# Constants loaded through ScalarE's queue, w1 directly behind the first x

**Trace summary.** The page is one execution under the profiler, slowest core; times in us unless marked ns, Lnnn a source line. Parts: engine busy times, 40 slices in busy tenths (PEclk is TensorE's granted clock), DMA queues, the critical chain, the costliest instruction groups (busy, mean ns, idle before and its releaser), DMA issues.

```text
span 1289.5 us, 24600 instructions; the slowest of 8 cores (1276.4 to 1289.5 us)
## 1 busy us (share of the span) xinstructions
PE 1110.8 (86%) x7994; PEld 767.6 (60%) x7994; DVE 973.1 (75%) x1710; ACT 745.0 (58%) x1209; POOL 141.6 (11%) x382
## 2 busy tenths in 40 slices
PE   0136656589999999999999999999999999999987
PEld 0124545466666767676666666676767676766433
DVE  3866566787978787878878696978787877868873
ACT  1258979856564747564656556464746565544730
POOL 0001502020202020110201020202020110000000
PEclk9997889789999999999999999999999999999999
DMA  8837814501010101010111101010101000000102
GB/s 246 266 144 255 298 60 164 170 12 66 34 66 34 51 17 66 34 66 34 66 34 34 67 33 67 33 67 24 51 26 67 34 34 34 34 34 34 66 34 82
DMA packets 23453, 97.92 MB, mean 76 GB/s; under 512 B 2848, under 2 KB 5536, under 8 KB 17952
## 3 DMA queue, kind: packets, MB, share of 16 engines
q1 hardware_dynamic: 23328, 96.35, 21.8%
HBM read 79.56 MB, written 16.78 MB: 75 GB/s over the span
## 4 chain that ended last, share of the span: by engine, by line
PE 55%; DVE 21%; issue 11%; DMA 5%; ACT 5%; SPq 1%; DVEq 1%; POOL 0%; ACTq 0%; POOLq 0%
PE psE L381 12%; PE psF L381 12%; PE psA L342 11%; PE psB L342 10%; DVE sb_bst L569 3%; DMA sb_raw<-w2r 3%; DVE sb_yv L674 3%; DVE sb_h L657 2%; DMA sb_raw<-w1r 2%; PE psC L367 2%; PE psD L367 2%; DVE sb_h L725 2%; DVE sb_cols L584 2%; DVE sb_acc L690 2%; ACT sb_raw L855 1%
## 5 line engine op out<-in xcount | busy, mean ns | idle before, releaser
L381 PE MATMUL psE<-sb_w2q,sb_h 128*128 128x512 fp8e4 x1024 | 388.5, 379 | 9.6 <-ACT sb_g L969 5.9
L381 PE MATMUL psF<-sb_w2q,sb_h 128*128 128x512 fp8e4 x1024 | 388.3, 379 | 0.0
L342 PE MATMUL psB<-sb_xqT,sb_w1q 128*128 128x256 bf16 x2048 | 252.8, 278 | 19.7 <-DVE sb_w1q L547 15.8
L342 PE MATMUL psA<-sb_xqT,sb_w1q 128*128 128x256 bf16 x2048 | 253.4, 278 | 12.7 <-DVE sb_w1q L547 10.7
L342 PEld LDWEIGHTS psB<-sb_xqT,sb_w1q 128*128 128x128 fp8e4 x2048 | 203.5, 100 | 71.5 <-issue 21.9
L342 PEld LDWEIGHTS psA<-sb_xqT,sb_w1q 128*128 128x128 fp8e4 x2048 | 203.8, 100 | 64.9 <-issue 14.9
L381 PEld LDWEIGHTS psE<-sb_w2q,sb_h 128*128 128x128 f16 x1024 | 100.1, 98 | 111.9 <-issue 15.1
L725 DVE TENSOR_TENSOR sb_h<-sb_h,sb_rb 128x1024 int16<-128x1024 f16 x128 | 156.0, 1219 | 5.6 <-ACT sb_rb L855 3.5
L381 PEld LDWEIGHTS psF<-sb_w2q,sb_h 128*128 128x128 f16 x1024 | 100.2, 98 | 98.5 <-issue 0.3
L914 ACT ACTIVATE sb_h<-psC,sb_convb 128x256 f16<-128x256 f32 x144 | 60.3, 470 | 137.5 <-PE psC L367 137.1
L914 ACT ACTIVATE sb_h<-psD,sb_convb 128x256 f16<-128x256 f32 x144 | 60.3, 470 | 137.0 <-PE psD L367 136.8
(11 more groups left out here) (133 smaller groups left out, 1226.3 us busy)
## 6 DMA issues: line engine op xcount, KB each, us to landing
sb_raw<-w2r SPq DMA_DIRECT2D x26, 1024.0 KB, 6.9
sb_xin<-x SPq DMA_DIRECT2D x16, 1024.0 KB, 5.3
sb_raw<-w1r SPq DMA_DIRECT2D x16, 1024.0 KB, 16.4
sb_xres<-x SPq DMA_DIRECT2D x32, 512.0 KB, 4.1
out<-sb_g SPq DMA_DIRECT2D x32, 512.0 KB, 2.9
sb_basis_f<-basis SPq DMA_DIRECT2D x1, 512.0 KB, 8.7
sb_basisT_f<-basisT SPq DMA_DIRECT2D x1, 512.0 KB, 8.6
sb_coef_f<-qc SPq DMA_DIRECT2D x1, 128.0 KB, 3.4
```

The lines of the kernel that those rows point to most:

```text
L342: mm = t.matmul(out=psAB[m % 2][:, cc * 256:(cc + 1) * 256], lhsT=w1q[:, 2 * m + cc, dk, :], rhs=xqT[p % 2][:, dk, :], start=(dk == 0), st ...
L381: mm = t.matmul(out=bank[:, 0:512], lhsT=ring[i % 3][:, c, 2 + tl * 128: 130 + tl * 128], rhs=w2q[:, c, o:o + 512], start=(c == 0), stop=( ...
```

**Timings so far.**

| what | value |
|---|---|
| time, median of 3 | 1291.84 us |
| the profiled execution: time, span of its slowest core | 1291.08 us, 1289.5 us |
| spans of the 8 cores | 1276.4 to 1289.5 us |
| PE / DVE / ACT / POOL busy, of the span | 86% / 75% / 58% / 11% |
| hardware DMA queue | 96.35 MB, 21.8% of 16 engines' span |
| packets in all; under 512 B; under 2 KB | 23453; 2848; 5536 |
| a load of x (one group), of a w1 block | 1024 KB each |
| basis and basisT, each | 512 KB |
| each of the four coefficient matrices | 128 KB |
| eyef, onem, mmat, emat, qrow, each | 64 KB |
| convw, convb; se, dlogit, oscale | 48, 16; 0.5 KB each |

**Reference program.**

```python
xn = layernorm(x)                                  # x: 16 x 2048 x 1024, f32
# linear attention with decay, rank 128
q_w, k_w, v_w, o_w = (basis @ c.T for c in (qc, kc, vc, oc))
scores = (xn @ q_w) @ (xn @ k_w).T                 # weighted by decay**(diff-1), diff > 0
s = (scores * decay_weights) @ (xn @ v_w) @ o_w.T * out_scale
# feed-forward, activations quantized to 8 bits, weights to -1, 0, 1
h = bit_linear(xn, w1)                             # w1: 4096 x 1024, scale = 1/mean|w1|
h = silu(depthwise_conv1d(h, conv_w, conv_b))      # 3 taps along the sequence
out = x + s * silu(bit_linear(h, w2))              # w2: 1024 x 4096, scale = 1/mean|w2|
```

**Patch.** ScalarE issues the sixteen constants at the start of its own program, and SyncE no longer does. SyncE issues x of group 0 and then the blocks of w1 at once; the load of x of group 1, with its wait, stands ahead of block 8 instead of ahead of block 5. The waits of blocks 10 and 15 stay.

```diff
 def sync_program(y):
             y.dma_start(out=dst, in_=src).then_inc(S["xl"], 16)
-        consts = [
-            (basis_f[:, :, :], din["basis"].rearrange("(c p) n -> p c n", p=128)),
-            (basisT_f[:, :], din["basisT"]),
...
-        assert len(consts) == 16
-        for dst, src in consts:
-            y.dma_start(out=dst, in_=src,
-                        allow_slow_non_contiguous=True).then_inc(S["const"], 16)
         for j in range(16):
-            if j == 5:
+            if j == 8:
                 load_x(y, 1)
             if j == 10:
                 y.wait_ge(S["cst"], 2)
...
 def scalar_program(s):
+        consts = [
+            (basis_f[:, :, :], din["basis"].rearrange("(c p) n -> p c n", p=128)),
+            (basisT_f[:, :], din["basisT"]),
+            (eyef[:, :], din["eyef"]), (onem[:, :], din["onem"]),
+            (mmat[:, :], din["mmat"]), (dtmask[:, :], din["emat"]),
+            (qrow[:, :], din["qrow"]), (convw[:, :], din["convw"]),
+            (convb[:, :], din["convb"]), (col(SE), din["se"]),
+            (col(DLG), din["dlogit"][0:1].partition_broadcast(128)),
+            (col(OSC), din["oscale"][0:1].partition_broadcast(128)),
+        ] + [(coef_f[:, k, :, :],
+              din[nm].rearrange("(c p) n -> p c n", p=128))
+             for k, nm in enumerate(("qc", "kc", "vc", "oc"))]
+        assert len(consts) == 16
+        for dst, src in consts:
+            s.dma_start(out=dst, in_=src,
+                        allow_slow_non_contiguous=True).then_inc(S["const"], 16)
         s.wait_ge(S["const"], 16 * 16)
```

**Estimate beforehand.** The prediction took the first 81 us as the bound, with compute engines waiting for the constants. Constants 15.4 us later, less 3.1 us of removed waits, put the sums 12.3 us later: 1304 us, range 1290 to 1308.

**Effect.** Slower: a run takes 1.8% more time than it did.

The kernel after takes 1317.02 us (median of 4, 1316.68 to 1317.39) against 1291.87 us of the kernel before on the same chip: a ratio of 1.0183, 95% interval 1.0167 to 1.02. It is 25.2 us slower; 1304 us were predicted.

The account below looks back on a forecast made before the run.

Parts of the forecast that it names:

- the alternation piece by piece: Transfer engines alternate between the queues by piece or transfer, so constants finish only when most of w1 is through; slower: 0.72.
- a shift of the constants: Later work is chained to the first 81 us, so later constants should delay the end nearly one for one.
- they land at 34 us, 15.4 us later: Landing of the constants, competing with x and eight blocks of w1: 11.3 MB at 325 GB/s, about 35 us.
- their issue takes 12 us either way: Issue of the constants: 12 us on either queue, so they still land near 18.5 us if queues share by bytes.
- The sum for the loss: Constants 15.4 us later, less 3.1 us of waits: sums over w1 end 12.3 us later, kernel at 1304 us.
- the 3.1 us less: VectorE's two waits for w1 amid its sums, 2.34 and 0.72 us, go with eight blocks queued early.
- the wait for block 15: VectorE's last wait for w1, 2.31 us, stays because block 15 still waits for the normalization of group 1.
- strongest way to the other side: Queues share by bytes, constants land near 18.5 us, 3.1 us are gained: 1288.8 us; chance of faster 0.2.

**Why the prediction was half right: the way, not the size.**

**The main cause, shown.** The change makes the kernel 25.2 us slower (1291.87 to 1317.02 us) because the constants land at 45.04 instead of 18.58 us, and all compute engines start behind them. They land late because the transfer engines take packets from the two loaded queues in turn: from 15 to 20 us SyncE's queue moved 211 packets with 1.56 MB and ScalarE's 212 with 0.11 MB, rows of 8 KB against pieces of mostly 512 B. While its loads were starved, ScalarE could not issue the next ones: the last of the sixteen was issued at 40.78 us, before at 13.11, and landed 4.2 us later. With w1 held until the constants had landed, they came at 17.20 us from the same ScalarE queue and the kernel took 1294.2 us, level with the 1293.68 us of the kernel before on that chip. With w1 in pieces of 1 KB, at the same bytes and order, they came at 32.13 us and the kernel took 1304.94 us.

**Right: constants starved by big rows, and a shift that reaches the end.** The prediction named the alternation piece by piece as one way to a loss and gave slower a chance of 0.72. It also said that a shift of the constants would pass almost one for one: 26.5 us at the constants, 23.4 us at the last sum over w1, 25.6 us in the span of the slowest core.

**Wrong: the term "they land at 34 us, 15.4 us later".** It measured 45.04 us, 26.5 us later, and these 11 us explain most of the 13 us by which 1304 us fell short. The term took the time at which all 11.3 MB would be through at the 325 GB/s of full queues, and let the constants end with w1. (The constants' 1,857 KB leave out one of the five 64 KB loads; their sizes add up to 1,921.5 KB, which changes the term by only 0.2 us.) But by packets x and eight blocks are few: 1,424 (a load of 1 MB counts 16 beyond its rows, which carry next to no data; 272 for x and 8 x 144), and the constants are 3,712. Turn for turn, w1 is nearly through when little over a third of the constants has gone: by 34 us, 1,300 packets of SyncE's queue and 1,273 of ScalarE's. The other 2,439 took another 11 us. At the 2,766 packets in 10 us that a run with five instead of eight blocks ahead showed they would take about 9 us, an estimate; the rest is a gap, as from 37 to 40 us ScalarE's queue moved only 174, and the first coefficient matrix was issued only at 39.25 us. That run, otherwise as the kernel after, repeats the pattern: with three blocks fewer in the way the constants landed at 35.09 us, and the kernel took 1309.24 us. To count the packets on both sides first would have shown that most of the constants were still to come when w1 ran out.

**Also missed: the issue stalls with the transfers.** The prediction's case for a gain rested on "their issue takes 12 us either way". The sum for the loss had no term for the issue at all. ScalarE's queue took until 42.1 us to accept the sixteen loads, and one of 0.5 KB held it for 11.00 us; with w1 held back the same load took 0.73 us and the last was accepted at 13.7 us. The coefficient matrices stand last in the list, so this delay falls on them in full: the last of them was issued 27.7 us later than before, and the constants landed 26.5 us later. It is the same cause seen from the issuing side, and the prediction took the issue as unchanged.

**Right beside late constants, but no gain by itself: the 3.1 us less.** The sum subtracted the 2.34 and 0.72 us that VectorE waited for w1 in the middle of its sums. In the kernel after the last sum is indeed only 23.4 us late where the constants are 26.5 us late, and the eight early blocks are the reason. From the landing of the constants to the last sum the eight cores took 60.6 to 63.1 us before and 59.1 to 60.4 us after; with the constants likewise on ScalarE's queue, but x of group 1 back ahead of block 5, they took 61.7 to 65.1 us, and VectorE waited 3.85 us for block 5 on the slowest core. That it comes to 3.1 us to the tenth is luck (on the mean of the eight cores it is 2.2 us): the wait for block 15, which the prediction left as it was, grew from 2.31 to 3.12 us, and a third wait of 0.31 us went as well. Where the constants land in time there is no gain: with them left on SyncE and only x of group 1 moved behind eight blocks, the kernel took 1294.01 us against 1293.68 us, no change within 0.1%. The two waits went, and the statistics of group 1 waited for x instead (1.55 us on the slowest core), while the wait for block 15 grew from 2.31 to 4.18 us. The "strongest way to the other side", a gain of 3.1 us if the constants land in time, is borne out by no run: with the constants at 18.54 us and eight blocks queued before x of group 1 there was none, nor with w1 held and the constants at 17.20 us, where x of group 1 kept VectorE waiting 6.03 us.

**The turns and their grain.** The Trainium skill (DMA: Bandwidth & Descriptors, "Queues, rings and completion order") says that each DMA engine takes its queues in turn and drains a packet, typically of some 9 to 17 descriptors, from one before it goes on. The turns are borne out here, and so is the direction of the prediction. The grain seen here is finer: the trace's packets are single rows (a block of w1 counts 128 of 8 KB), and these pass in equal numbers, 211 to 212 and 781 to 780 in 5 us, and 44 to 46 and 40 to 38 in the single microseconds from 15 and from 16 us. No view shows the order on a single engine.

**Open.** On the slowest cores the shift grows from 23.4 us at the last sum over w1 to 25.3 us at the first matmul of the second layer. In this stretch the granted clock was lower in places (0.72 against 0.81 in one pair of matching windows of 30 us) and higher in others (0.78 against 0.73), but no run isolates these 1.9 us, and the slowest core isn't the same one. Nor does a run divide the constants' 26.5 us between the turns of the transfer engines and the issue that they hold up: with w1 in pieces of 1 KB all sixteen were issued by 20.7 us, and still landed only at 32.13 us.

**What to carry to other kernels.**

A second queue gives a load no lane of its own: while both queues hold work, count each side's packets, not its bytes, and let the one with many small pieces finish before the large rows are queued, above all when every engine waits for the last of them. Price such a load as the time until the big queue is nearly empty, plus what is left of the small pieces at their own rate, plus the loads that the issuing engine could not hand over before. And a load moved behind others to keep one engine fed only pays if what it now delays isn't the next thing that this engine needs.

**What the runs showed of the hardware that was not expected.**

- Two loaded queues pass packets in equal numbers, to within one in 5 us: 211 to 212 at 8 KB against small pieces, 216 to 216 with five blocks ahead, 781 to 780 with 1 KB pieces of w1.
- A starved queue stops the engine that issues on it: ScalarE's sequencer was held 11.00 us by one load of 0.5 KB, against 0.73 us without w1 on the other queue. It goes the other way too: with w1 in 1 KB pieces SyncE needed 35.26 instead of 8.50 us for the same eight loads. Nothing else was due on ScalarE here; what it costs where compute stands behind such a load, no run shows.
- From 24 to 34 us, with the other queue nearly empty, ScalarE's queue moved 2,766 packets with 1.48 MB: some 0.28 packets a nanosecond over the 16 engines, so a count of small packets is a price in itself.
